# A three-way gated convolution layer: GpSimd makes the gate product of six of an image's 32 half tiles, not five

### Which function is being tuned?

```python
def _gate(z, w, b):
    return jax.nn.sigmoid(_conv7(_zpool(z), w, b))      # _zpool: max and mean over axis 1
mean = x.mean(axis=(0, 2, 3), keepdims=True)
var = x.var(axis=(0, 2, 3), keepdims=True)
x_norm = (x - mean) * jax.lax.rsqrt(var + EPS)
x_norm = x_norm * bn_w.reshape(1, -1, 1, 1) + bn_b.reshape(1, -1, 1, 1)
x1 = jnp.transpose(x_norm, (0, 2, 1, 3))
o1 = jnp.transpose(_gate(x1, wH, bH) * x1, (0, 2, 1, 3))
x2 = jnp.transpose(x_norm, (0, 3, 2, 1))
o2 = jnp.transpose(_gate(x2, wW, bW) * x2, (0, 3, 2, 1))
o3 = _gate(x_norm, wS, bS) * x_norm
out = (o1 + o2 + o3) / 3.0
return x + gamma * out
```

### What was edited?

Half tile 29 joins ON_POOL. For 15 of the 16 images GpSimd multiplies this half tile from a copy of the gates in SBUF that ScalarE makes, and VectorE does not multiply it. The waits follow from the same list: `pool_units` and `dve_units` count with it, ScalarE's `scaled` of step 31 waits for GpSimd's product of step 29, and ScalarE's copy of step 1 waits for the addition of step 29 of the image before.

```diff
@@ -89,7 +89,7 @@
     H_CONV = {15 + n: range(2 * TAPS * n // 5, 2 * TAPS * (n + 1) // 5) for n in range(5)}
     H_SIGMOID = max(H_CONV) + 1
     FILL = UNITS - LEAD
-    ON_POOL = (1, 5, 15, 19, 23)
+    ON_POOL = (1, 5, 15, 19, 23, 29)
     assert max(STACK_NEW) < UNITS and min(POOLS) > min(S_MAX) and min(EARLY) > max(SIGMOID) - UNITS
```

### What does the profiler show before the change?

How to read it: one execution, slowest core, us unless ns; L and a number is a source line. 1 busy time by engine, 2 the same in 40 slices (tenths; PEclk the granted TensorE clock), 3 DMA queues, 4 the chain that set the end, 5 groups by cost and what they waited for, 6 DMA issues and landing times.

```text
span 2557.1 us, 57799 instructions
## 1 busy us (share of the span) xinstructions
PE 1981.3 (77%) x20344; PEld 1405.9 (55%) x20344; DVE 2415.5 (94%) x1730; ACT 2094.3 (82%) x2554; POOL 2242.4 (88%) x1304
## 2 busy tenths in 40 slices
PE   6899899899896777777777877777677776777874
PEld 6788789889895543444434444344344443444431
DVE  7899999999998999999999999999999999999996
ACT  6788888888886788878888887888878888888875
POOL 8899999999996598888888988889888898888988
PEclk9899999999997877787777777777777777677675
DMA  9999999999970399999999999999999999999985
GB/s 329 409 411 389 361 338 371 372 335 372 364 287 13 105 325 316 326 311 317 325 324 329 324 317 320 315 317 319 313 318 313 328 324 322 321 323 324 322 308 225
DMA packets 254637, 810.74 MB, mean 317 GB/s; under 512 B 48378, under 2 KB 59940, under 8 KB 254500
## 3 DMA queue, kind: packets, MB, share of 16 engines
q1 hardware_dynamic: 251096, 802.33, 89.2%
q10 hardware_dynamic: 3404, 6.30, 0.6%
HBM read 532.19 MB, written 276.34 MB: 316 GB/s over the span
## 4 chain that ended last, share of the span: by engine, by line
issue 32%; POOL 28%; DMA 21%; ACT 8%; DVE 3%; SPq 3%; PE 2%; ACTq 1%; POOLq 1%; DVEq 0%
POOL image L549 21%; DMA out<-image 17%; ACT normed L594 6%; DMA image<-in_x 4%; POOL gates_sb L543 3%; SPq L382 1%; DVE wmax L859 1%; DVE cmax_b L869 1%; ACTq L594 1%; DVE scaled L886 1%; POOL ws_parts L529 1%; POOL z_h L517 1%; POOL gate_ws L532 1%; POOL scaled L497 1%; PE csum_ps L941 1%
## 5 line engine op out<-in xcount | busy, mean ns | idle before, releaser
L549 POOL TENSOR_TENSOR image<-image,scaled 128x1024 f32<-128x1024 f32 x419 | 988.5, 2367 | 177.9 <-DVE scaled L886 177.2
L638 ACT ACTIVATE normed<-image,small 128x1024 f32<-128x1024 f32 x512 | 631.4, 1235 | 157.7 <-DMA image<-in_x 118.4
L694 ACT ACTIVATE scaled<-image,small 128x1024 f32<-128x1024 f32 x496 | 613.0, 1236 | 117.5 <-POOL image L549 114.0
L594 ACT ACTIVATE normed<-image,small 128x1024 f32<-128x1024 f32 x512 | 589.0, 1150 | 72.6 <-issue 15.6
L859 DVE TENSOR_REDUCE wmax<-normed 128x16 f32<-128x2048 f32 x256 | 581.5, 2271 | 24.8 <-ACT normed L638 23.8
L1011 PE MATMUL csum_ps<-normed,mean_strip 128*32 128x128 f32 x8192 | 425.2, 343 | 229.7 <-ACT normed L638 209.0
L869 DVE TRANSPOSE_TENSOR_REDUCE cmax_b<-normed 128x64 f32<-128x2048 f32 x256 | 589.1, 2301 | 0.0
L785 DVE SCALAR_TENSOR_TENSOR gates_ps<-image,small,gates_ps 128x1024 f32<-128x1024 f32 x480 | 586.1, 1282 | 0.0
L886 DVE TENSOR_TENSOR scaled<-gates_ps,scaled 128x1024 f32<-128x1024 f32 x421 | 505.9, 1202 | 28.3 <-ACT scaled L694 23.7
L920 PE MATMUL conv_ps<-ident,image 128*128 128x128 f32 x4096 | 499.1, 285 | 24.8 <-ACT normed L611 14.7
L1011 PEld LDWEIGHTS csum_ps<-normed,mean_strip 128*32 128x32 f32 x8192 | 248.6, 132 | 463.4 <-ACT normed L638 374.3
(11 more groups left out here) (116 smaller groups left out, 1704.5 us busy)
## 6 DMA issues: line engine op xcount, KB each, us to landing
image<-in_x SPq DMA_DIRECT2D x256, 1024.0 KB, 7.5
out<-image SPq DMA_DIRECT2D x512, 512.0 KB, 5.2
image<-in_x SPq DMA_DIRECT2D x480, 512.0 KB, 5.0
kept_pools<-normed ACTq DMA_DIRECT2D x16, 384.0 KB, 6.4
z_h<-kept_pools SPq DMA_DIRECT2D x32, 128.0 KB, 3.5
pix<-via_s SPq DMA_DIRECT2D x240, 12.0 KB
bands<-via_lines SPq DMA_DIRECT2D x1, 2688.0 KB, 13.2
z_w<-kept_pools SPq DMA_DIRECT2D x16, 128.0 KB, 4.6
```

Of the source, the lines that this page charges most:

```text
L549: pool.tensor_tensor(image[:, r, f, :], image[:, r, f, :], product, ALU.add).then_inc(added, 1)
L594: act.activation(square_junk, image[:, k, f, :], ACT.Square, bias=col(SHIFT, f), accum_out=squares[:, n, k, f:f + 1]).then_inc(squared, 1)
L638: act.activation(normed[:, k % 2, f, :], image[:, k, f, :], ACT.Identity, scale=col(A, f), bias=col(D, f)).then_inc(normed_ready, 1)
L694: act.activation(scaled_unit(s, last), image[:, r, f, :], ACT.Identity, scale=col(A3, f), bias=col(D3, f)).then_inc(scaled_ready, 1)
```

### How fast was the old version?

| | |
|---|---|
| time, median of 3 runs | 2568.39 us (2559.68 to 2570.0) |
| the profiled execution, own time | 2558.82 us |
| its span in the trace | 2557.1 us |
| busy over the span | DVE 94%, POOL 88%, ACT 82%, PE 77% |
| mean busy us in eight windows of 104.8 us in phase 2 | DVE 101.62, POOL 91.59, ACT 86.32, PE 78.09 |
| share of the DMA engines in those windows | 0.92 to 0.95, 311 to 323 GB/s |
| waits of DVE in 1,400 us of phase 2 (1000 to 2400) | 20.1 us on ACT's `scaled`, 20.0 us on ACT's `normed`, 2.9 us on PE's gates |
| waits of POOL there | 142.0 us on DVE's product |
| waits of ACT there | 111.1 us on the reload by DMA, 82.1 us on POOL's additions, 28.7 us on PE |

### Faster or slower?

The edit hardly moved the run time (+0.19%).

| | before | changed |
|---|---|---|
| median of 17 runs | 2566.26 us (2558.36 to 2571.17) | 2570.42 us (2563.65 to 2574.56) |
| ratio | | 1.0019, 95% interval 1.001 to 1.0028 |
| span of the profiled execution | 2557.1 us | 2568.5 us |

The change makes the kernel slower by 0.19%, about 5 us. The time lies in the predicted range, but on the other side of no change: 3 us gained were forecast. The two profiled executions differ by 11.4 us, more than the medians do: single executions of one kernel spread over 10 us and more, and the traced one of the kernel before (2558.82 us) was among its fastest. So the traces are used for where time goes inside a step, and the repeated runs for how much of it arrives.

What follows compares the result with a forecast made beforehand. VectorE was taken to set the pace in phase 2. Between 18 us gained (2550 us) and 15 times 0.4, 6 us, lost, the sum was put near 3 us gained: 2565 us, range 2545 to 2585.

Steps and rivals of the forecast that it cites:

- VectorE sets the pace, and 1.20 us for each of 15 images bounds the gain at 18 us: Phase 2, VectorE: busy 101.62 of 104.8 us; one 1.20 us product less in 15 images gains at most 18 us.
- The copy pushes `normed` of step 31 back, and VectorE loses at once what it saved: Steps 29 to 31: 1.00 us more on ScalarE ends `normed` at 1610.06; VectorE waits 1.6 us, starts `wmax` 0.4 us later.
- In images in which ScalarE isn't held up so, part of the gain stays: Steps 29 to 31, images without that ScalarE hold-up: VectorE keeps part of its 1.20 us; no separate size given.
- Later waits of VectorE take up some of the loss: VectorE after `wmax` of step 31: its later waits take up some of the 0.4 us; no separate size given.
- The strongest way to a slower kernel: GpSimd's later additions of half tiles 29 to 31 delay stores and reloads; each image loses about 1 us: 2583 us.

### Why was the prediction wrong?

- **The main cause.** The change makes the kernel 0.19% slower (1.0019 of before, 1.001 to 1.0028) because of ScalarE's copy of the gates, not because of GpSimd's product. In the changed kernel ScalarE's `normed` of step 31, which VectorE's maximum `wmax` reads, ended 1.16 us later, and VectorE waited for it. One idle copy of 1.00 us added to the kernel before on ScalarE at step 29 of each image's 32 gave 1.0022 (1.001 to 1.0034); the product alone on GpSimd gave 1.0001 (0.9989 to 1.0013); the change without the copy gave 1.0000 (0.9988 to 1.0013).
- **VectorE sets the pace, and 1.20 us for each of 15 images bounds the gain at 18 us.** VectorE was indeed busy 101.62 of 104.8 us before, and 100.44 after. The bound was sound as arithmetic, but it says nothing of what arrives: in steps 29 to 31 ScalarE was nearly as close to the path as VectorE, with 0.34 us to spare on average between the end of `normed` of step 31 and the start of VectorE's `wmax`. The Trainium skill, "Perfetto Trace Analysis", section "Identifying the Most-Contended Engine", says to optimise the engine with the highest occupancy first. This trace agrees on which engine that is; relieving it by 1.20 us an image gave no gain here, since it only met the next engine's result sooner.
- **The copy pushes `normed` of step 31 back, and VectorE loses at once what it saved.** Right in kind, but the loss was put at half its size. The prediction read a wait of 1.6 us for VectorE and a start of `wmax` 0.4 us later. In the changed kernel VectorE waited 0.88 us before the product of step 30, for its input `scaled` from ScalarE, and 1.02 us before `wmax` of step 31 on average, 1.9 us in all, and steps 29 and 30 grew from 6.74 to 7.60 us in the mean (6.65 to 7.42 in the median). `normed` of step 31 ended 1.16 us later, counted from the start of step 29 (7.57 after 6.41), and not 1.00: 0.86 us of it lie between the start of ScalarE's `scaled` of step 29 and that end, where the copy stands, and 0.30 us come from `scaled` of step 29 itself, which started 0.76 us after VectorE's `wmax` in place of 0.46. Of the 1.16 us the spare time took up 0.31, as `wmax` now starts 0.03 us after `normed` ends; the other 0.85 us are the growth.
- **"In images in which ScalarE isn't held up so, part of the gain stays": this is the step that failed.** With it a reading that pointed to a loss of 0.4 us an image, 6 us in all, became a forecast of 3 us gained. If the hold-up is ScalarE's wait for a GpSimd addition ahead of `scaled` of step 29, 0.67 us in the image that was read, images without it were the rule, and they kept nothing: in 12 of 15 images of the kernel before that wait was 0.2 us or less. If it is ScalarE's work without a gap from `scaled` of step 29 to `normed` of step 31, there are no other images: no gap in it was over 0.22 us in any of the 15. In the changed kernel 13 of 15 images had the wait at 0.1 us or less; their steps 29 and 30 took 6.97 to 8.89 us, and the two held up for 0.67 and 0.69 us took 7.21 and 7.20. In the kernel before 12 of 15 took 6.64 or 6.65. That the time lay within the forecast range of 2545 to 2585 us is owed to the width of the range and not to this sum.
- **Later waits of VectorE take up some of the loss.** Not shown. 0.86 us times 15 is 12.9 us, and about 5 us arrived by the repeated runs (0.19% of 2566). But in the two traces the other 29 steps took 96.90 after 96.97 us, so nothing was taken up there, and the executions traced differ by 11.4 us. For the copy alone 0.61 us (7.35 less 6.74, the means) times 15 is 9.2 us, and the ratio gives 5.6 us, 2.6 to 8.7; there the other 29 steps took 96.71 us, 0.26 less. Why less arrives than the steps lose stays open.
- **The strongest way to a slower kernel was put on GpSimd: later additions delay stores and reloads.** Not the cause. With the product alone GpSimd's addition of half tile 29 came 1.3 us later and that of 31 only 0.1 us later; the time didn't move. With the change and no copy the addition of 29 came 1.7 us later, and the ratio was 1.0000. With the product alone GpSimd's waits on VectorE's products fell from 142.0 to 113.7 us in 1,400, so they covered it. The Trainium skill, same page, section "Optimizing Scalar/DVE Operations", warns that GpSimd and VectorE share an SBUF read port, so that moving work between them might not help. No sign of that here: VectorE's products took 1203 ns after 1202, GpSimd's additions 2365 as before.
- **What became of the gain with ScalarE out of the way.** With the copy left out and another ScalarE task, the stack copy of 1.02 us, moved from step 30 to 31, VectorE did get its whole 1.1 us in steps 29 and 30 (5.55 us after 6.65), and the kernel still stood at 0.9997 of before (0.9983 to 1.0011). ScalarE's waits on reloads rose from 111.1 to 144.7 us in 1,400, and steps 0 to 5 of the next image took 18.85 us in place of 17.79. The additions of half tiles 28 to 31, which free the buffers for the reloads, ended later or hardly sooner, since GpSimd had more work there and not less: 2.99 after 2.84 us, 7.77 after 5.92, 10.09 after 9.26, 12.43 after 12.60, from the start of step 29. So there is a ring, from the addition through store and reload to `normed` six steps later, and here it didn't get shorter when VectorE did. Not shown is what share of this is GpSimd's delay of the additions of 29 and 30 and what share is the pace of the ring itself; that would need VectorE relieved with nothing put on GpSimd.

### What carries over to other kernels?

When work moves from the busiest engine to another, look for the engine that has to help with the move (here ScalarE's copy out of PSUM) and for its spare time at that very step: 0.3 us of spare time couldn't take a copy of 1.0 us, though the engine was idle for 18.5 of 104.8 us in the phase (86.32 busy). If the forecast leans on other stretches being unlike the one that you read, look at them before: here the trace of the kernel before held all 15, and in none did ScalarE have a gap over 0.22 us in that stretch. Relief for one engine can be lost if the buffers don't come round sooner too: follow the ring from the last use of a buffer through store and reload to the next use before counting it.

### What did the runs show of the hardware?

The operations kept their times: a PSUM to SBUF copy of 128x1024 float32 on ScalarE took 1.00 us from either PSUM tile, a float32 multiplication of that size 2.36 us on GpSimd and 1.20 us on VectorE, and none of them changed when the others' work moved. What was not expected is how little an engine at 97% says: adding 1.00 us an image to ScalarE, at 82% of the span, cost 5.6 us (2.6 to 8.7), and taking 1.20 us an image from VectorE, with that copy left out, gained nothing that the runs show (1.0000, 0.9988 to 1.0013).
